# A four-layer audio tower: the tile layer's normalisation, signs and sort are merged and re-laid, and the second attention's score products read 32 rows instead of 17

### What does this kernel compute?

```python
# second attention
Q = Q.reshape(B * H, L, dh); K = ...; V = ...          # dh = 16
attn = softmax(einsum('bqd,bkd->bqk', Q, K) * dh ** -0.5)
context = einsum('bqk,bkd->bqd', attn, V)
...
# tile network; its x is itself _layernorm(h)
xn = (x - mu) * rsqrt(var + EPS) * gamma + beta
tile_sigs = sign(Wd.mean(axis=1))
cluster_sigs = sign(tile_sigs.reshape(C, TPC, D).mean(1))
in_sigs = sign(xf)
best_c = argmax(in_sigs @ cluster_sigs.T)
local_best = argmax(scores of the 8 tiles of best_c)
tidx = best_c * TPC + local_best
...                                                    # every token through its tile's spline
return x + y
```

### What was edited?

Wider score products, one merged normalisation stage, another layout in the sort.

The score products of the second attention read all 32 partitions of a head's group; the 15 added ones hold zeros. One stage makes both normalisations of the tile layer from the same centred piece (the second's divisor is Ln of var (1 + EPS) + EPS squared) and the tokens' signs behind them, piece by piece. The load of the tile weights and their sums move into two normalisations between the second attention and its expert layer. The tie-breaking bias of the scores enters as a one-row product; the one-hot matrix is read in memory order by the rank products; blocks per tile are counted by rounding; the offset of a tile is a third, one-row product; and the placement multiplies by the one-hot matrix at once.

```diff
 # second attention, both score products
-                    at = slice(32 * g, 32 * g + FIELD)
+                    at = slice(32 * g, 32 * g + 32)
...
-def route_stage(nc, chip, dram):
+def tile_norm_stage(nc, chip, src, dst, twice):
...
+            square(0)
+            for n in range(N):
+                if n + 1 < N:
+                    square(n + 1)
+                act.wait_ge(averaged, n + 1)
...
+                nc.scalar.activation(rstd[...], var, ACT.Ln, bias=chip.eps[:, 0:1]).then_inc(logged, 1)
+                nc.scalar.activation(rstd2[...], var, ACT.Ln, bias=chip.eps_squared[:, 0:1], scale=1.0 + EPS)
...
+                nc.scalar.activation(rstd[...], rstd[...], ACT.Exp, scale=-0.5).then_inc(rooted, 1)
+                nc.scalar.activation(rstd2[...], rstd2[...], ACT.Exp, scale=-0.5).then_inc(rooted_twice, 1)
...
+            for n in range(N):
+                nc.vector.tensor_tensor(halves(dst[:, cols]), cen[n % 3], halves(rstd[:, n % 2, :]), ALU.mult)
+                nc.vector.tensor_tensor(halves(twice[:, cols]), cen[n % 3], halves(rstd2[:, n % 2, :]), ALU.mult)
+                if n >= 1:
+                    signs(n - 1)      # affine, is_gt, is_lt minus is_gt, over 1024 tokens
+            signs(N - 1)
...
 # sort
-        one = one_t[:, :].rearrange("p (t n) -> p n t", t=TILES)
-        upto = upto_t[:, :].rearrange("p (t n) -> p n t", t=TILES)
+        one = one_t[:, :].rearrange("p (t n) -> p t n", t=TILES)
+        upto = upto_t[:, :].rearrange("p (t n) -> p t n", t=TILES)
...
+                nc.tensor.matmul(chip.bank[b][:, 0:wide], chip.ones_bf[0:1, :], chip.tile_bias[0:1, 0:wide], ...)
...
-                nc.tensor.matmul(chip.bank[g][:, :], chip.ones_bf[:, :], upto[:, tiles, :], start=True, stop=False)
-                nc.tensor.matmul(chip.bank[g][:, :], chip.not_before[:, :], one[:, tiles, :], start=False,
+                nc.tensor.matmul(chip.bank[g][:, :], chip.ones_bf[:, :], upto[:, :, tiles], start=True, stop=False)
+                nc.tensor.matmul(chip.bank[g][:, :], chip.not_before[:, :], one[:, :, tiles], start=False, stop=False)
+            pe.wait_ge(step, 11)
+            for g in range(RBANKS):
+                nc.tensor.matmul(chip.bank[g][:, :], chip.blocks_row[0:1, :],
+                                 first_blk[0:1, :].unsqueeze(2).broadcast_to([1, TILES, RB]), start=False,
...
-            then(nc.vector.tensor_tensor(one[:, :, :], key[:, :, :], best[:, :].unsqueeze(2).broadcast_to(big),
-                                         ALU.is_equal))
+            then(nc.vector.tensor_tensor(one[:, :, :],
+                                         key[:, :, :].rearrange("p n t -> p t n"),
+                                         best[:, :].unsqueeze(1).broadcast_to(by_tile), ALU.is_equal))
...
-            then(nc.vector.tensor_tensor(cmp[:, :, :], count[:, :].unsqueeze(2).broadcast_to(cm),
-                                         row(chip.multiples[:, :], cm), ALU.is_gt))
-            then(nc.vector.tensor_reduce(nblk[:, :], cmp[:, :, :], AX.X, ALU.add))
+            then(nc.vector.tensor_scalar(nblk[:, :], chip.bank[RBANKS][:, 0:TILES], 1.0 / P, (P - 1.0) / (2 * P),
+                                         ALU.mult, ALU.add))
+            then(nc.vector.tensor_scalar(nblk[:, :], nblk[:, :], ROUND, None, ALU.add))
+            then(nc.vector.tensor_scalar(nblk[:, :], nblk[:, :], -ROUND, None, ALU.add))
...
-                nc.vector.tensor_tensor(key[:, tiles, :], chip.bank[g][:, :].rearrange("p (n t) -> p n t", t=TILES),
-                                        row(offset[:, :], [P, RB, TILES]), ALU.add).then_inc(placed, 1)
+                nc.vector.tensor_tensor(key[:, tiles, :].rearrange("p n t -> p t n"),
+                                        chip.bank[g][:, :].rearrange("p (t n) -> p t n", t=TILES),
+                                        one[:, :, tiles], ALU.mult).then_inc(placed, 1)
-            then(nc.vector.tensor_tensor(key[:, :, :], key[:, :, :], one[:, :, :], ALU.mult))
...
 # load_tile_constants, make_tile_constants: beside the normalisations behind the second attention
+    for k in range(4):
+        sp.dma_start(chip.tile_wd[:, tiles, :], rows[:, tiles, 0:P]).then_inc(chip.tile_wd_in, 16)
...
+    if 1 <= n <= 4:
+        dve.wait_ge(chip.tile_wd_in, 64)
+        nc.vector.tensor_reduce(chip.tile_sums[:, tiles], chip.tile_wd[:, tiles, :], AX.X, ALU.add)
```

More of the change, by code:

```diff
@@ L2239 @@
 PER_BANK = CH // SIGS
-def route_stage(nc, chip, dram):
+def tile_norm_stage(nc, chip, src, dst, twice):
     with ExitStack() as ctx:
[L2249 to L2252, removed]
+        sb, sem = open_stage(nc, ctx, "ln6")
+        W = 2 * CH
+        N = NTOK // W
+        sq = sb("sq", [P, 2, W])
+        rstd = sb("rstd", [P, 2, W])
+        rstd2 = sb("rstd2", [P, 2, W])
+        pos_sig = sb("pos_sig", [P, 2, W], BF16)
         above = sb("above", [P, SIGS])
-        pos_sig = sb("pos_sig", [P, NTOK], BF16)
-        loaded = [sem("loaded0"), sem("loaded1")]
-        summed = sem("summed")
         filled = sem("filled")
+        centred = sem("centred")
+        squared = sem("squared")
+        averaged = sem("averaged")
+        logged = sem("logged")
+        logged_twice = sem("logged_twice")
+        rooted = sem("rooted")
+        rooted_twice = sem("rooted_twice")
+        scaled = sem("scaled")
+        scaled_twice = sem("scaled_twice")
+        affine = sem("affine")
+        signed = sem("signed")
         step = sem("step")
         block = ctx.enter_context(nc.Block())
[L2261 to L2267, removed]
+        cen, var = chip.pairs[0:3], chip.pairs[3]
         @block.gpsimd
@@ L2271, in _, with subtract_mean, take_mean @@
             nc.gpsimd.memset(chip.ones_bf[:, :], 1.0).then_inc(filled, 1)
+            nc.gpsimd.memset(chip.blocks_row[:, :], float(P)).then_inc(filled, 1)
             nc.gpsimd.memset(chip.not_first[:, :], 1.0).then_inc(filled, 1)
-            pool.wait_ge(filled, 2)
+            pool.wait_ge(filled, 3)
             nc.gpsimd.memset(chip.not_first[:, :].rearrange("p (t n) -> p t n", n=NTILE)[:, :, 0:1],
                              0.0).then_inc(filled, 1)
+        @block.tensor
+        def _(pe):
+            def subtract_mean(n):
+                if n >= 3:
+                    pe.wait_ge(scaled_twice, n - 2)
+                for k in range(2):
+                    mm = nc.tensor.matmul(cen[n % 3][:, k, :], chip.centre[:, :],
+                                          src[:, n * W + k * CH:n * W + (k + 1) * CH])
+                mm.then_inc(centred, 1)
+            def take_mean(n):
+                pe.wait_ge(squared, n + 1)
+                if n >= 1:
+                    pe.wait_ge(logged_twice, n)
+                for k in range(2):
+                    mm = nc.tensor.matmul(var[:, k, :], chip.average[:, :], sq[:, n % 2, k * CH:(k + 1) * CH])
+                mm.then_inc(averaged, 1)
+            subtract_mean(0)
+            for n in range(N):
+                if n + 1 < N:
+                    subtract_mean(n + 1)
+                take_mean(n)
@@ new lines, in _, with square @@
+        @block.scalar
+        def _(act):
+            act.preload_act_table_set(LN_EXP_SET)
+            def square(n):
+                act.wait_ge(centred, n + 1)
+                if n >= 2:
+                    act.wait_ge(averaged, n - 1)
+                nc.scalar.activation(sq[:, n % 2, :].rearrange("p (k c) -> p k c", k=2), cen[n % 3],
+                                     ACT.Square).then_inc(squared, 1)
+            square(0)
+            for n in range(N):
+                if n + 1 < N:
+                    square(n + 1)
+                act.wait_ge(averaged, n + 1)
+                if n >= 2:
+                    act.wait_ge(scaled_twice, n - 1)
+                nc.scalar.activation(rstd[:, n % 2, :].rearrange("p (k c) -> p k c", k=2), var, ACT.Ln,
+                                     bias=chip.eps[:, 0:1]).then_inc(logged, 1)
+                nc.scalar.activation(rstd2[:, n % 2, :].rearrange("p (k c) -> p k c", k=2), var, ACT.Ln,
+                                     bias=chip.eps_squared[:, 0:1], scale=1.0 + EPS).then_inc(logged_twice, 1)
+                act.wait_ge(logged, n + 1)
+                nc.scalar.activation(rstd[:, n % 2, :], rstd[:, n % 2, :], ACT.Exp, scale=-0.5).then_inc(rooted, 1)
+                act.wait_ge(logged_twice, n + 1)
+                nc.scalar.activation(rstd2[:, n % 2, :], rstd2[:, n % 2, :], ACT.Exp,
+                                     scale=-0.5).then_inc(rooted_twice, 1)
+            act.preload_act_table(ACT.Exp)
@@ L2279, in _ @@
             dve.wait_ge(chip.a3_in, chip.a3_count)
-            nc.vector.tensor_copy(chip.not_before[:, :], chip.not_before32[:, :]).then_inc(step, 1)
-            xg = chip.xfT[:, :, :].rearrange("p b t -> p (b t)")
-            nc.vector.tensor_scalar(xg, xg, chip.f2_gamma[:, 0:1], chip.f2_beta[:, 0:1], ALU.mult,
```

(128 more changed lines are left out.)

10 lines of the change are left out of this document (2 added, 8 removed).

### What does the profiler show before the change?

One profiled execution on the slowest core, in us unless ns is written; L12 is line 12 of the kernel. 1 busy time (PEld: TensorE's weight loads), 2 busy tenths in 40 slices (PEclk: granted clock), 3 DMA queues, 4 the chain that ended last, 5 costly groups with the idle time before them and its releaser, 6 DMA issues. The chain is left out here.

```text
span 4822.8 us, 78086 instructions
## 1 busy us (share of the span) xinstructions
PE 4032.2 (84%) x23175; PEld 2486.7 (52%) x23175; DVE 2673.9 (55%) x7373; ACT 2232.7 (46%) x5399; POOL 1346.8 (28%) x1756
## 2 busy tenths in 40 slices
PE   7999995788886799969999999996268888588695
PEld 4555552333334455536666666662157777256353
DVE  0566665334434132346666666664579999365464
ACT  2556553333344233335445445444068887144342
POOL 0333330100000710512222222221255554300735
PEclk8999997678777899979999999998589999698897
DMA  2400000122211211210000000001112221100233
GB/s 108 136 0 0 0 0 0 49 47 53 51 36 20 79 45 35 68 61 1 1 1 1 1 1 1 1 1 29 34 57 59 59 59 51 44 1 1 88 86 90
DMA packets 278520, 175.53 MB, mean 36 GB/s; under 512 B 144737, under 2 KB 257554, under 8 KB 277138
## 3 DMA queue, kind: packets, MB, share of 16 engines
q1 hardware_dynamic: 253954, 122.48, 9.2%
q0 software_dynamic: 24320, 49.91, 3.6%
HBM read 113.77 MB, written 74.76 MB: 39 GB/s over the span
## 5 line engine op out<-in xcount | busy, mean ns | idle before, releaser
L2600 PE MATMUL psum<-spl_table,spl_part 128*128 128x128 f32 x3360 | 405.7, 279 | 24.6 <-DVE spl_part L2680 24.6
L2600 PEld LDWEIGHTS psum<-spl_table,spl_part 128*128 128x128 f32 x3360 | 384.7, 192 | 45.3 <-DVE spl_part L2680 42.5
L2647 ACT ACTIVATE spl_line<-spl_hn,spl_coef 128x128 f32<-128x128 f32 x896 | 366.9, 484 | 0.0
L2680 DVE SCALAR_TENSOR_TENSOR spl_part<-spl_hn,spl_line 128x128 f32<-128x128 f32 x1680 | 349.3, 284 | 11.7
L1809 PE MATMUL psum<-at_both 128*128 128x128 f32 (+2 forms) x1536 | 329.7, 358 | 0.2 <-DVE at_bent L1930 0.2
L444 POOL TENSOR_SCALAR at_probs<-at_probs,at_inverse 128x371 f32<-128x371 f32 x384 | 219.8, 592 | 393.4 <-DVE at_inverse L600 393.4
L1102 DVE TENSOR_REDUCE at_qk<-psum 128x2 f32<-128x742 f32 x192 | 178.5, 931 | 270.0 <-PE psum L964 268.9
L1953 POOL TENSOR_SCALAR at_probs<-at_probs,at_inverse 128x128 f32<-128x128 f32 (+2 forms) x384 | 194.9, 521 | 466.6 <-DVE at_inverse L1917 459.1
L1809 PEld LDWEIGHTS psum<-at_both 128*128 128x128 f32 x1536 | 246.0, 190 | 111.0 <-issue 56.1
L561 ACT ACTIVATE at_probs<-at_probs,at_negmax 128x371 f32<-128x371 f32 x384 | 228.8, 597 | 157.3 <-DVE at_negmax L589 157.3
L1846 ACT ACTIVATE at_both<-psum 128x256 f32<-128x256 f32 (+2 forms) x192 | 114.7, 598 | 402.9 <-DVE at_both L1895 402.9
(11 more groups left out here) (408 smaller groups left out, 8921.7 us busy)
## 6 DMA issues: line engine op xcount, KB each, us to landing
ex_xs<-part_x SPq DMA_DIRECT2D x240, 64.0 KB, 1.9
part_y<-ex_y SPq DMA_DIRECT2D x240, 64.0 KB, 1.5
flat_qkv<-at_tok SPq DMA_DIRECT2D x48, 256.0 KB, 2.0
at_flat<-flat_qkv SPq DMA_DIRECT2D x96, 100.0 KB, 2.4
part_x<-in_zeros SPq DMA_DIRECT2D x17, 512.0 KB, 11.2
sorted_x<-in_zeros SPq DMA_DIRECT2D x14, 512.0 KB, 24.4
spl_xs<-sorted_x SPq DMA_DIRECT2D x112, 64.0 KB, 1.7
sorted_y<-spl_y SPq DMA_DIRECT2D x112, 64.0 KB
```

Source lines behind the costliest of these rows:

```text
L2600: nc.tensor.matmul(Y[k % 2][:, 0:P], part[:, k % 2, g, :], table[:, k, P:2 * P], start=(at == 0), stop=False)
L2647: nc.scalar.activation(to[:, k % 2, g, :], hn[:, k % 2, :], ACT.Identity, scale=coef[:, k, g:g + 1], bias=coef[:, k, GRID + g:GRID + g + 1 ...
L2680: nc.vector.scalar_tensor_tensor(out=part[:, j, g, :], in0=hn[:, j, :], scalar=g / GRID, in1=line[:, j, g, :], op0=ALU.is_ge, op1=ALU.mult ...
```

### How fast was the old version?

| what | before |
|---|---|
| time, median of three runs | 4831.44 us (4824.76 to 4842.5) |
| the profiled execution: its time; its span | 4824.57 us; 4822.8 us |
| granted TensorE clock, mean of the span | 0.901 |
| second attention's score products, first to last start | 886.5 to 1439.9 us |
| its two score products (L964, L984), records of 17 rows | 768 each; 210.5 and 207.3 us busy between 850 and 1450 us |
| TensorE's wait for the load of at_ctok, between 850 and 1450 us | 47.6 us |
| product of 128 rows (L997) in one attention row | starts at 1222.81, 24 records, 3.19 us |
| first multiply of the tile layer's normalisations; last sign; end of the sort's last reduction | 3306.51; 3385.71; 3451.33 us |
| ScalarE, one piece of a normalisation: Square, Ln, Exp | 1.016, 1.114, 1.057 us |
| signs of the tokens: affine, is_gt, signs | 5.91 + 3.52 + 6.56 us |
| sums of the tile weights, x4 | 2.28 us each, 4.0 us of waits for their load |
| sort: two key steps, maximum, comparison, scan | 3.36 + 3.36, 3.35, 14.66, 6.56 us |
| sort: count by comparison and its sum | 3.36 + 3.35 us |
| sort: rank products (L2363, L2364), 12 | 1.48 us each, one every 1.28 us |
| sort: six placements, product with the one-hot, last sum | 0.69 or less each, 7.82, 3.35 us |

### Did it help?

Change in run time: -2.4%.

The changed kernel takes 4722.48 us (median of four runs, 4715.03 to 4726.49) against 4836.97 us before on the same chip (median of four runs; the table before has the first three): a ratio of 0.9763, 95% interval 0.9735 to 0.9791, which is 115 us less (101 to 128). The profiled execution took 4715.03 us, its span is 4713.2 us.

The account below looks back on a forecast made before the run. It took TensorE's clock to pace the second attention and a VectorE and ScalarE chain the tile layer. Gains 43 + 27 - 5 + 48 = 113 us, slightly less taken for the clock, gave 4725 us, range 4670 to 4775.

Parts of the forecast that it names:

- The clock in the second attention: Second attention: score products over 128 array rows instead of 68 halve the half-clock spell, 3 us times 16, 48 us.
- The merged normalisation: Tile layer: ScalarE needs about 5.6 us a block with waits; first block to last sign about 36 us, 43 saved.
- The sort: Tile layer's sort: two key steps and the count go, comparison falls towards 6 us, product joins six placements; about 27 saved.
- What it costs: Earlier normalisation: four sums of 2.3 us and 4 MB of load beside it add about 5 us.
- The fear: Second attention: wider score products lose overlap, 0.41 us more per 384 groups of four, about 4925 us; slower given 0.02.

### Why was the prediction right?

**The time and its causes.** 4725 us was forecast, in 4670 to 4775, and 4722.48 was measured. Two independent causes make the gain. The tile layer's part (one pass for both normalisations and the signs, and a shorter sort) gave 73 us: with the attention's score products put back to 17 rows and nothing else undone, the kernel took 0.9848 of the time before (0.983 to 0.9866). The score products over 32 rows gave 36 us: put alone into the kernel before, they made it 0.9926 of its time (0.9903 to 0.9949).

**The clock in the second attention: right in mechanism, too large in size, and spread over the rows otherwise than I summed.** I held that products over 17 rows of TensorE's array look too weak to bring its clock back after a wait, that it stays at 0.50 until the wide products of the same row of tokens run, and that 32 rows would halve that spell: 16 token rows times 3 us, 48 us. The trace of the change shows 44.6 us in that stage, but three traces with 32 rows give 525.0, 531.1 and 541.4 us for it against 569.6 before, and the run with this part alone says 36 us (25 to 47), so 48 is just above what it holds. The token rows are not equal either. Up to the first residual sum the changed trace gained 13.3 us: the stage's first 64 us hold no wait for a load, and the clock there was 0.59 with TensorE busy for 61.2 of them, and is 0.84 over the first 66 us now. The fifteen rows from there on gained 31.3 us together, 2.1 each instead of 3: some became about 4 us shorter (30.6 to 31.1 us, where rows took 34.1 to 36.3), others hardly shorter (33.7 to 35.5). With 24 rows, 7 of them zeros, the kernel was 17 us faster (10 to 24).

That the clock and not some other virtue of 32 rows is the way shows in the products themselves: the same two records take as long with 32 rows as with 17, 0.99 us in a cold spell and 0.58 us at 1.00. TensorE before, then after:

```profile
1216.07 0.99 PE L964 MATMUL psum<-at_kT,at_qT 17*128 17x371 f32 x2
...
1226.40 0.58 PE L964 MATMUL psum<-at_kT,at_qT 17*128 17x371 f32 x2
```

```profile
1146.22 0.99 PE L964 MATMUL psum<-at_kT,at_qT 32*128 32x371 f32 x2
...
1150.17 0.58 PE L964 MATMUL psum<-at_kT,at_qT 32*128 32x371 f32 x2
```

It was also tested apart from them. With the score products left at 17 rows and four products of 128 rows issued into the wait of 3.4 us for the load of at_ctok (the context of a token row, read back from memory), the clock stayed at 1.00 over the best rows, such a row took 29.7 us where one took 34.6, and the kernel was 26 us faster (17 to 35). In other rows of that run the clock fell to 0.50 although TensorE had paused for 0.63 us only, so the wait that I named is one way into a cold spell and not the only one. Before the change the clock was 1.00 ahead of a wait of 3.73 us and 0.50 behind it. The Trainium skill, page "TensorE: Matmul & The Clock Gate", section "What's actually happening", says that the clock gate answers to how busy the engine has been; this trace agrees for that wait, and by the profile's busy time the page does not tell why the first 64 us, busy for 61.2, had 0.59.

**The merged normalisation: right within 3 us, but the engine named as its pace was the wrong one.** I took 36 us from the first multiply to the last sign instead of 79, with ScalarE at 5.4 us a piece as the limit. It took 32.8 us. ScalarE starts its instructions about every 1.0 us, less than the recorded 1.1, so five make 4.8 us a piece; VectorE, with two multiplies and three sign steps that start after 1.1, 1.1, 0.9, 0.7 and 1.1 us, needs 5.05 us from 3278.59 to 3283.64, without a pause, and sets the pace. With the merged stage taken apart into two normalisations and a stage of signs, the same stretch took 70.4 us and the kernel 35 us more than with the whole change. Of the 46.4 us that the stretch lost, about 33 are the one pass and about 13 the tile weights' sums and the waits for their load, which no longer lie there.

**The sort: the chain was right as a sum, its start was missed.** I took 27 us off. VectorE's chain went from 61.0 to 33.8 us, which is 27.2: the comparison fell to 5.35 us (6 forecast), the six placements with the product in them took 5.36 us (six times 1) where placements and product took 15.0 one after the other (3433.01 to 3447.98), and the count by comparison is gone. Two terms were off with opposite sign: I let both key steps of 3.36 us go and one stayed, while the placements with the product saved 9.6 us, or 7.3 less the 2.30 us that VectorE now waits for TensorE before them, where my 27 leaves about 5 for them. But from the last sign to the first sort step it is now 8.5 us where it was 4.6, so 23.3 was gained. The term that I left out is the tie-breaking bias: seven products of 504 or 432 columns with one row each stand between the scores. TensorE's timeline after, and the windows' clock:

```profile
3297.14 0.57 PE L2423 MATMUL psum<-tile_bias,ones_bf 1*128 1x504 bf16 x1 [12.95 <-PEq L2244]
...
3303.94 0.54 PE L2426 MATMUL psum<-sigs,in_sigs 128*128 128x72 bf16 x6
...
3325.67 0.63 PE L2437 MATMUL psum<-sort_one,not_before 128*128 128x512 bf16 x1
...
3329.16 0.38 PE L2436 MATMUL psum<-sort_upto,ones_bf 128*128 128x512 bf16 x1
```

```profile
3297.00:3305.00 8.00, 7.35 (x55) 3.62 (x55) 0.00 (x0) 4.02 (x7) 0.00 (x0) 0.50 0.01 2
3325.00:3329.00 4.00, 3.87 (x11) 1.51 (x12) 2.04 (x9) 0.00 (x0) 0.00 (x0) 0.53 0.00 0
```

The scores took from 3297.14 to 3304.48, 7.3 us, at a clock of 0.50 after 12.95 us in which TensorE did nothing; without the bias they took 3.03 us before, also at 0.50 (over 3386 to 3389).

**What it costs: right in kind, 3 us instead of 5.** I took 5 us for the load and the four sums beside an earlier normalisation. VectorE there in the changed trace:

```profile
1451.39 2.28 DVE L2921 TENSOR_REDUCE tile_sums<-tile_wd 128x16 f32<-128x2048 f32 x1
```

The sums took 2.28 us each on a VectorE that in the trace before was idle for 0.5 to 2.2 us a piece there, and the two normalisations with what follows took 3.0 us more than before.

**The fear** was that four products in four row groups would lose their overlap and cost 0.41 us more per group of four, 157 us in all. With 32 rows the groups still start 0.41 us apart (1150.17 and 1150.58 in one row of the changed trace), so nothing of it came.

**Luck in the sum.** The forecast gains add up to 113 us; 109.6 lie between the two spans and 115 between the medians. That is better than the terms: taken alone, the score products gave 36 us for 48, and the tile layer gave 73 for 65, where the normalisation was taken too low and the bias not at all. These errors are of opposite sign, and that they nearly cancel is luck.

### What carries over to other kernels?

Look at the granted clock of a stage before its busy share: where TensorE is busy all the time at 0.50, the loss is in the clock and not in the amount of work, and here zero rows that cost no time, or wide products in a wait, gave 17 to 36 us of a stage of 570. Neither held the clock in every row, so such a gain is to be measured and not summed as equal rows. Where two stages make the same intermediate, one pass over it saves more than its arithmetic, since each piece goes through all engines once and the next piece fills the gaps; work out each engine's sum per piece from start-to-start times, not from recorded durations. When work moves to TensorE behind a pause, price it at the clock that it has there (0.50 behind 12.95 us here).

### What did the runs show of the hardware that was not expected?

The clock's answer to rows is not all or nothing: 17, 24 and 32 rows gave 0.58 or 0.59, 0.65 and 0.85 in the first 63 us of the stage (the added rows hold zeros) and 569.6, 551.7 and 525.0 to 541.4 us for the stage. Two traces with 17 rows agree within 0.6 us, three with 32 rows spread over 16 us.

A layout that TensorE reads in steps cost it more here (a factor of 3) than the lower clock level does (a factor of 2). The rank products of the kernel before read 2-byte elements 96 bytes apart (TensorE's timeline and the clock, before):

```profile
3386.25 3.03 PE L2353 MATMUL psum<-sigs,in_sigs 128*128 128x72 bf16 x48 [34.65 <-PEq L2248]
...
3425.08 1.48 PE L2364 MATMUL psum<-sort_one,not_before 128*128 128x512 bf16 x1
3426.36 1.48 PE L2363 MATMUL psum<-sort_upto,ones_bf 128*128 128x512 bf16 x1
```

```profile
3423.00:3439.00 16.00, 15.32 (x13) 2.04 (x14) 12.27 (x16) 0.00 (x0) 0.00 (x0) 0.50 0.00 1
```

They start 1.28 us apart at a clock of 0.50. Read in runs of eight neighbours they start 0.42 us apart at about the same clock (3325.25 to 3325.67, 0.53 over that window), and 0.21 us apart once it has risen (3329.16 to 3329.37). The Trainium skill, page "SBUF — State Buffer", section "Door 1: The DMA port swizzle", says that accesses which move to a new 16-byte line pay and that eight 2-byte elements make one; the factor of 3 here agrees with it in kind, and the factor itself is of this trace. On VectorE the same comparison of 3072 elements in each partition took 14.66 us while it wrote 2-byte results 96 bytes apart and 5.35 us while it read 4-byte inputs 256 bytes apart and wrote in order. No run here separates the two sides of that.
